# Casting expert weights tile by tile, and a buffer of its own for the last x tile, in an attention and mixture-of-experts kernel

### What is the reference?

```python
# attention: 4 heads, dk 256, dv 512, chunked recurrence with a decaying state S
q, k, v, g = x @ Wq, x @ Wk, x @ Wv, x @ Wg
gk = log_sigmoid(x @ Wgk + bgk) / 16
o = chunk_simple_gla(q, k, v, gk)
o = rms_norm(o) * gnorm_w * (g * sigmoid(g))
x = layernorm(x + o @ Wo)
# experts: the 2 best of 8 for each token
probs = softmax(x @ router_w)
top_p, top_e = top_k(probs, 2)
y = sum_k top_p[k] * (gelu(x @ w_in[e_k] + b_in[e_k]) @ w_out[e_k] + b_out[e_k])
x = layernorm(x + y)
```

### Which lines change?

The casts are no longer issued all at once. GpSimd waits for tile t's decayed k (`v_kd`), issues that tile's share of casts (two each for the first two tiles, one each for the next twelve), then the number scatters of tile t - 2. The casts go by experts in the order 0, 3, 6, 1, 2, 4, 5, 7; the first six have a semaphore of their own (`c_tabf`), for which the lane loads wait, and the others (`c_tab`) are waited for before the indirect weight loads of the expert stage. The last x tile has its own place in `BIG` (in the gate weights, free after their last use) and its load goes behind lane 0's loads and ahead of lane 1's; lane 2's first load now comes behind the normalisation of the last tile.

```diff
+CAST_ORDER = (0, 3, 6, 1, 2, 4, 5, 7)
+CASTS = [2, 2] + [1] * 12 + [0, 0]
...
+        xf15 = BIG[:, 3 * LANE - LANE:3 * LANE - LANE + 2048].bitcast(F32)
...
-            for t in range(NT):
+            for t in range(NT - 1):
                 if t > 0:
                     e.wait_ge(s["v_xp"], t)
                 else:
...
                 e.dma_start(out=xf, in_=x_h[cs(t), :]).then_inc(s["x_in"], 16)
                 if t > 0:
                     e.dma_start(out=xrow[cs(t - 1), :], in_=xpt[:, cs(t - 1, 1024)]).then_inc(s["d_xr"], 16)
-                if t == NT - 2:
-                    e.wait_ge(s["c_tab"], 16 * 4 * NE)
-                    e.wait_ge(s["p_v"], 4 * NT)
-                    e.wait_ge(s["p_k"], 2 * NT)
-                    preload(e, 0, 0, wit)
-                    preload(e, 0, WROW, wot)
-                    e.wait_ge(s["p_g"], 4 * NT)
-                    preload(e, 1, 0, wit)
-                    preload(e, 1, WROW, wot)
+            e.wait_ge(s["c_tabf"], 192)
+            e.wait_ge(s["p_v"], 4 * NT)
+            e.wait_ge(s["p_k"], 2 * NT)
+            preload(e, 0, 0, wit)
+            preload(e, 0, WROW, wot)
+            e.wait_ge(s["p_g"], 4 * NT)
+            e.dma_start(out=xf15, in_=x_h[cs(NT - 1), :]).then_inc(s["x15_in"], 16)
+            preload(e, 1, 0, wit)
+            preload(e, 1, WROW, wot)
+            e.wait_ge(s["v_xp"], NT - 1)
+            e.dma_start(out=xrow[cs(NT - 2), :], in_=xpt[:, cs(NT - 2, 1024)]).then_inc(s["d_xr"], 16)
+            e.wait_ge(s["v_xp"], NT)
+            e.dma_start(out=xrow[cs(NT - 1), :], in_=xpt[:, cs(NT - 1, 1024)]).then_inc(s["d_xr"], 16)
             preload(e, 2, 0, wit)
             e.wait_ge(s["p_wo"], 2 * NT)
             preload(e, 2, WROW, wot)
-            e.wait_ge(s["v_xp"], NT)
-            e.dma_start(out=xrow[cs(NT - 1), :], in_=xpt[:, cs(NT - 1, 1024)]).then_inc(s["d_xr"], 16)
...
-            for ee in range(NE):
+            def cast(i):
+                ee = CAST_ORDER[i // 2]
+                done = s["c_tabf"] if i < 6 else s["c_tab"]
                 rows = slice(ee * 128, (ee + 1) * 128)
...
+                if i % 2 == 0:
+                    e.dma_start(out=wit[rows, 0:8192], in_=win_h[rows, :],
+                                max_dma_last_dim=8192).then_inc(done, 16)
+                    e.dma_start(out=wit[rows, 8192:WROW],
+                                in_=bin_h[ee:ee + 1, :].broadcast_to([128, 1024])).then_inc(done, 16)
+                else:
+                    e.dma_start(out=wot[rows, 0:8192], in_=wout_h[rows, :],
+                                max_dma_last_dim=8192).then_inc(done, 16)
+                    e.dma_start(out=wot[rows, 8192:WROW],
+                                in_=bout_h[ee:ee + 1, :].broadcast_to([128, 1024])).then_inc(done, 16)
+
+            def scatter_tok(r):
+                e.wait_ge(s["v_pos"], r + 1)
+                for k in range(2):
+                    e.indirect_dma_start(
+                        out=tok, out_offset=bass.IndirectOffsetOnAxis(ap=postab[:, 2 * r + k:2 * r + k + 1], axis=0),
+                        in_=tokid[:, r:r + 1], in_offset=None).then_inc(s["d_tok"], 16)
+
             e.wait_ge(s["d_fill"], 16)
             e.wait_ge(s["c_const"], 128)
             for t in range(NT):
...
+                e.wait_ge(s["v_kd"], t + 1)
+                for i in range(sum(CASTS[:t]), sum(CASTS[:t + 1])):
+                    cast(i)
+                if t >= 2:
+                    scatter_tok(t - 2)
+            scatter_tok(NT - 2)
+            scatter_tok(NT - 1)
...
             for j in range(3):
                 gather_x(j)
+            e.wait_ge(s["c_tab"], 320)
             for lane in range(3):
```

More of the change, by code:

```diff
@@ L30 @@
 FAR = 20000.0
-SEMS = ["c_const", "c_small", "c_wq", "c_wk", "c_wv", "c_wg", "c_wo", "c_tab", "c_pre0", "c_pre1", "c_pre2",
+SEMS = ["c_const", "c_small", "c_wq", "c_wk", "c_wv", "c_wg", "c_wo", "c_tabf", "c_tab", "x15_in", "c_pre0", "c_pre1", "c_pre2",
         "xb0", "xb1", "xb2", "xb8", "x_in", "o0_out", "o1_out", "o2_out", "v_init", "v_wo",
@@ L770, in sumsq @@
                 e.drain()
-                e.activation(junk, xf, AF.Square, accum_out=stv[:, 8:9]).then_inc(s["a_sq"], 1)
+                e.activation(junk, xf if r < NT - 1 else xf15, AF.Square, accum_out=stv[:, 8:9]).then_inc(s["a_sq"], 1)
             def rstd(r):
@@ L957, in res @@
                 e.wait_ge(s["p_wo"], 2 * r + 1 + half)
-                if half == 0:
+                x = xf if r < NT - 1 else xf15
+                if half == 0 and r < NT - 1:
                     e.wait_ge(s["x_in"], 16 * (r + 1))
-                e.scalar_tensor_tensor(xf[:, cs(half, 512)], PAH[half], 1.0, xf[:, cs(half, 512)],
+                elif half == 0:
+                    e.wait_ge(s["x15_in"], 16)
+                e.scalar_tensor_tensor(x[:, cs(half, 512)], PAH[half], 1.0, x[:, cs(half, 512)],
                                        ALU.mult, ALU.add,
@@ L979, in norm @@
                 e.wait_ge(s["a_rstd"], r + 1)
-                e.tensor_scalar(xpt[:, cs(r, 1024)], xf, stv[:, 4:5], stv[:, 10:11],
+                e.tensor_scalar(xpt[:, cs(r, 1024)], xf if r < NT - 1 else xf15, stv[:, 4:5], stv[:, 10:11],
                                 ALU.add, ALU.mult).then_inc(s["v_xp"], 1)
```

### What did one profiled run look like?

How to read it: one execution, slowest core, us unless ns; L and a number is a source line. 1 busy time by engine, 2 the same in 40 slices (tenths; PEclk the granted TensorE clock), 3 DMA queues, 4 the chain that set the end, 5 groups by cost and what they waited for, 6 DMA issues and landing times.

```text
span 1275.3 us, 18495 instructions; the slowest of 8 cores (1245.2 to 1275.3 us)
## 1 busy us (share of the span) xinstructions
PE 945.4 (74%) x5632; PEld 479.4 (38%) x5632; DVE 562.3 (44%) x1335; ACT 416.8 (33%) x833; POOL 254.5 (20%) x268
## 2 busy tenths in 40 slices
PE   2248999999999999709999971079869998988300
PEld 1114454445444454304544430035435544544100
DVE  2004655565555655405555650323324432432387
ACT  1103445444454444403444440022212221221243
POOL 9000000000000000000000000244425543442362
PEclk9769999999999999959999986579989998998755
DMA  9999999999999999841011199412682247245485
GB/s 146 172 166 166 126 114 127 119 107 124 119 118 129 105 119 127 33 17 27 1 26 26 34 192 152 133 43 69 254 283 67 67 158 256 70 141 209 139 267 188
DMA packets 51326, 157.36 MB, mean 123 GB/s; under 512 B 16224, under 2 KB 16608, under 8 KB 48672
## 3 DMA queue, kind: packets, MB, share of 16 engines
q0 software_dynamic: 36544, 110.47, 52.0%
q1 hardware_dynamic: 14688, 45.71, 15.0%
HBM read 342.98 MB, written 60.64 MB: 316 GB/s over the span
## 4 chain that ended last, share of the span: by engine, by line
PE 49%; DMA 14%; issue 11%; DVE 7%; ACT 6%; DVEq 5%; another core or an unknown queue 3%; ACTq 3%; POOL 1%; POOLq 0%; SPq 0%
PE PA L400 17%; PE PA L500 6%; PE PC L674 4%; PE PD L675 4%; PE T L363 3%; DMA WORK<-x 3%; DMA WORK<-xrow,TK 3%; DMA BIG<-wk 3%; PE PA L652 2%; PE PA L650 2%; DMA TK<-tok,idx 2%; ACT WORK L750 2%; PE PB L650 2%; PE PB L652 2%
## 5 line engine op out<-in xcount | busy, mean ns | idle before, releaser
L400 PE MATMUL PA<-BIG,WORK 128*128 128x512 bf16 x1536 | 368.1, 388 | 114.8 <-DVE WORK L928 36.7
L400 PEld LDWEIGHTS PA<-BIG,WORK 128*128 128x128 bf16 x1536 | 145.8, 100 | 290.6 <-issue 151.0
L290 POOL DMA_INDIRECT tok<-tokid_s,postab x32 | 30.9, 964 | 748.1 <-DVE postab L1024 743.2
L674 PE MATMUL PC<-BIG,WORK 128*128 128x512 bf16 x312 | 123.4, 395 | 1.4 <-ACT WORK L847 1.4
L675 PE MATMUL PD<-BIG,WORK 128*128 128x512 bf16 x312 | 123.0, 394 | 0.0
L500 PE MATMUL PA<-BIG,WORK 128*128 128x512 bf16 x512 | 122.1, 383 | 1.1 <-DVE BIG L1162 1.0
L363 PE MATMUL T<-idbf_s,WORK 128*128 128x128 bf16 x880 | 70.0, 225 | 50.2 <-DMA WORK<-xrow,TK 44.7
L843 ACT ACTIVATE WORK<-WORK 128x1024 bf16<-128x1024 f32 x39 | 41.2, 1057 | 161.9 <-DVE WORK L1195 161.8
L363 PEld LDWEIGHTS T<-idbf_s,WORK 128*128 128x128 bf16 x880 | 60.1, 101 | 77.6 <-issue 54.2
L847 ACT ACTIVATE WORK<-T 128x1024 bf16<-128x1024 bf16 x39 | 40.0, 1025 | 103.5 <-PE T L363 103.5
L1209 DVE TENSOR_TENSOR WORK<-PC,BIG 128x512 bf16<-128x512 f32 x39 | 27.0, 692 | 95.0 <-PE PD L675 92.9
(11 more groups left out here) (197 smaller groups left out, 1467.3 us busy)
## 6 DMA issues: line engine op xcount, KB each, us to landing
wit<-win POOLq DMA_DIRECT2D x8, 2048.0 KB
wot<-wout POOLq DMA_DIRECT2D x8, 2048.0 KB
yrow<-WORK SPq DMA_DIRECT2D x39, 256.0 KB
WORK<-x SPq DMA_DIRECT2D x16, 512.0 KB
out<-BIG SPq DMA_DIRECT2D x16, 512.0 KB, 3.4
BIG<-wit SPq DMA_DIRECT2D x3, 2304.0 KB, 40.8
BIG<-wot SPq DMA_DIRECT2D x3, 2304.0 KB, 41.0
BIG<-wv POOLq DMA_DIRECT2D x1, 4096.0 KB, 57.1
```

What stands on the lines that cost most here:

```text
L400: i = e.matmul(dst, xfm[:, cs(c)], W[:, base + c * stride:base + c * stride + 512], start=(c == 0), stop=(c == 7))
L674: e.matmul(PC[:, :], hc, wout_of(j, c * 1024, 512), start=(c == 0), stop=(c == 7))
```

### What were the times without the change?

| | |
|---|---|
| Time, median of 3 runs | 1290.37 us (1289.38 to 1293.72) |
| Profiled execution | 1277.46 us, span 1275.3 us on core 0, the slowest |
| Spans of the 8 cores | 1245.2 to 1275.3 us |
| TensorE busy | 945.4 us, 74% |
| VectorE busy | 562.3 us, 44% |
| ScalarE busy | 416.8 us, 33% |
| DMA share and rate in 40 slices | see below |
| Software queue | 110.47 MB, 52.0% of 16 engines |
| Hardware queue | 45.71 MB, 15.0% |

### What did the forecast say?

The attention stage was taken to run at TensorE's pace, about 40.3 us a tile, broken by two waits. Gains of 39.7 + 27 = 67 us at most, less 3, gave 64: 1290.4 - 64 = 1226 us, range 1212 to 1248.

### Faster or slower?

Run time went up by 6.0%.

The kernel after took 1372.53 us (median of 4 runs, 1363.54 to 1412.79), against 1292.05 us for the kernel before; the ratio is 1.0603 (95% interval 1.0544 to 1.0661). The profiled execution took 1363.54 us; its slowest core is core 6 with a span of 1361.0 us, 85.7 us more than the 1275.3 us of before. One run of each of these two kernels (1412.79 and 1356.04 us) fell in a slower state, in which cores show a lower granted clock whatever the kernel, and the ratios in this document leave such runs out.

The account below looks back on a forecast made before the run.

Parts of the forecast that it names:

- 39.7 us gap: Attention stage: the k projection due 40.3 us after 523.94 starts at 603.92, so 39.7 us are lost.
- the 34.5 us gap of before: TensorE's "issue" gap at 537.47, 34.5 of the 39.7 us lost; taken for nine tiles' scatters draining, instruction fetch stuck behind.
- the wait for the last x tile: VectorE waits 31.9 us for the last x tile, issued at 755.73 behind the loads of lanes 0 and 1.
- Step 1: Attention stage: spreading casts and scatters over the tiles, a pair of scatters at a time, wins back the whole 39.7 us.
- Step 2: Last x tile in its own place, behind lane 0 only: 31.9 us wait gone, 5 us given back, 27 us gained.
- The rival: Scatter pairs hold TensorE 5 us in 14 tiles (70 us), later lanes 15 us more: near 1308 us; slower 0.02.

### Why was the prediction wrong?

The forecast was 1226 us, 64 us faster; measured were 1372.5 us, 80 us slower (ratio 1.0603, 1.0544 to 1.0661).

**The main cause.** The change puts the scatters of token numbers, two for each tile of 128 tokens, between the casts of the experts' weights, and while such a scatter is in flight the core's other transfers are slow. A 4096-byte cast packet took 569 ns from 260 to 290 us before the change and 2730 ns after it. Ten attention tiles took 508.4 us where the same ten had taken 442.9, a 39.7 us gap included, and in 81.7 of these 508.4 us TensorE stood still with nothing to wait for in the profile, up to 25.2 us at a time. With the scatters of 14 tiles left out of the kernel after, the tiles took 40.2 to 40.6 us each and the kernel 1252.9 us. With the scatters all in place but each number in 64 bytes of its own, the kernel took 1218.2 us (0.949 of the kernel before, 0.939 to 0.959). With the numbers still 4 bytes but 64 bytes apart, it took 1221.7 us (0.960, 0.957 to 0.964). So the cost is made by many small writes packed 4 bytes apart in DRAM. It reaches the time through the standstills of TensorE and, behind the tiles, through slow scatters and gathers of numbers (19.3 us). What TensorE waits for in a standstill is not shown.

**What the forecast had right.** It named the scatters as the source of the 34.5 us gap of before: without the scatters of tiles 0 to 13 the kernel before has no gap and TensorE is busy for 31.9 of those 35 us. That instruction fetch was stuck behind them is not shown: the one fetch in that gap took 1.0 us, and the fetches of 4.9 to 21.1 us near it on other cores of that execution don't end with their cores' gaps. The forecast also said that the wait for the last x tile would go, and it went.

**Step 1 that failed: "I expect the whole 39.7 us back".** The forecast took the gap for many scatters draining together, and allowed 3 us in all for pairs of scatters spread over the tiles. In the kernel before, the tiles after 604 us, with one pair each, do run at 40.2 to 40.4 us. But in those tiles no cast was left to be slowed, and beside nearly all the casts no scatter moved: all scatters lay behind the last cast on the queue, the first scatter packets were seen at 504 us and the last cast packets at 522 us. Where the kernel before ran scatters beside other loads, its trace had the price: 316 GB/s from 740 to 750 us and 61 GB/s in the ten microseconds after a scatter, and 18 GB/s from half-busy engines in the gap itself. Few bytes from busy engines can mean slow packets, and the gap was read as many small packets draining. In place of 39.7 us won, 105.9 us are lost over ten tiles (508.4 less ten times 40.25), 65.5 more than before.

**Step 2, mis-sized: 32 us won from the wait for the last x tile, 5 us given back, 27 us net.** The wait itself came of the scatters too: in the kernel before without the scatters of tiles 0 to 13, the load lies behind the same loads of expert weights and VectorE doesn't wait for it. Moving the load takes the wait away, but then the last scatter runs beside the loads of expert weights into the third area (lane 2). With this half of the change alone, the wait for the last scatter rose from 7.1 to 23.5 us on the eight cores (mean 13.1) to 22.7 to 39.1 us (mean 31.1). So some 18 us were given back where 5 were allowed. The kernel took 1273.5 us beside 1290.1 us (0.9895, 0.9795 to 0.9995), by the ratio some 14 us won in place of 27. In the full change the last scatter took 32.8 us on the slowest core and the gather of numbers behind it 15.8.

**The rival.** The way to be slower that the forecast named was each pair of scatters behind a fresh cast holding TensorE some 5 us, which would have ended near 1308 us. That is what happened, at twice the price, 10.6 us a tile over ten tiles. Slower had been given a chance of 2%.

**What the change is worth without this.** With each number in 64 bytes of its own the kernel before took 1213.2 us (0.9535, 0.9491 to 0.958), and the kernel after 1218.2 us (0.949, 0.939 to 0.959): the intervals overlap, and the casts cost the tiles nothing visible in either order. With 4-byte numbers 64 bytes apart, the kernel after was 0.7% slower than that kernel before. So without the slow scatters the change measures under 1%, once faster and once slower, as both holes of the old kernel were made by its scatters.

**Two rules on such writes.** The Trainium skill, page "DMA: Bandwidth & Descriptors", section Specifications, says that transfers below 512 B are done as read-modify-write. By that rule alone the 4-byte numbers would cost as much 64 bytes apart as side by side; the runs differ, 1221.7 us at 64 bytes against 1372.5 us side by side, so the measurement puts the weight on where the writes land. The Trainium skill, the same page, section "Back-pressure in remote DMA", says that stalled writes stall the other queues of the DMA engine that makes them. It speaks of writes to another core. Here the target is local DRAM, and the trace shows the same picture: in the kernel after, x tiles, loads of expert weights and instruction fetches, all on other queues, had packets of up to 11.1, 14.4 and 18.8 us, and none over 5 us with 64 bytes for each number. That it is the same mechanism is not shown.

What stays open: whether the waiting is in the memory or in the DMA engines, what TensorE waits for in its standstills, and how far apart two writes must be; only 4 and 64 bytes were run.

### What carries over to other kernels?

Look at GB/s against DMA share, not at either alone: engines at their full share that move a quarter of the usual bytes may be held up by something in flight, as here by the scatters, and that something should be found before it is moved among other transfers. That two kinds of transfer "run side by side at no cost" counts only for a stretch in which both were moving; on one queue a thing issued early may move hundreds of microseconds later. When a kernel scatters small items to neighbouring places in DRAM, try 64 bytes for each item: with that one edit the kernel before became 4.7% faster, and the kernel after went from 6.0% slower than the kernel before to 5.1% faster.

### What did the runs show of the hardware?

- Scatters of 128 numbers of 4 bytes to neighbouring places slow the core's other transfers while they are in flight: cast packets from 569 to 2730 ns, loads of expert weights from 316 to 61 GB/s. Written 64 bytes apart, or as 64-byte pieces, the same scatters leave cast packets at means of 518 to 607 ns from 260 to 480 us.
- The last such scatter took 11.8 us to land on core 0 before, where 16 GB/s moved beside it, and 27.6 to 39.3 us on the cores shown of four other kernels, with 4.7 MB of loads beside it; as 64-byte pieces it took 9.2 us beside the same loads.
- TensorE can stand still while scatters are in flight: 81.7 us over ten tiles without a releaser in the profile, 25.2 us at the longest, and 0.1 us with 64-byte pieces. An instruction fetch of 18.8 us overlaps the longest stop. TensorE's granted clock is a mean of 0.67 of full speed from 260 to 290 us, between its levels of 1.2 and 2.4 GHz, where it had been 1.00 before the change; it fell while TensorE stood still.
- A scatter's own packets (32 bytes each) have a median of 15 ns in the traces of both kernels, so a list of DMA time by queue doesn't show what it does to others.
